# A GNN kernel on one core: the second edge layer's stages set further apart, and its sums per node made from bf16 parts

## The chip, the cores and the metric

The kernel runs on 1 core of one Trainium2 chip. The time is that of the device, in microseconds, from the first to the last instruction with what the launch adds around it; lower is better. TensorE (PE), VectorE (DVE), ScalarE (ACT), GpSimd (POOL) and the DMA queues, fed by SyncE (SP) and POOL, run side by side and meet through semaphores.

## The reference

Two layers of a graph network with 50000 nodes and 50000 edges, 64 features, f32. `dst` is sorted. Only the second layer is touched:

```python
x_i = x[idx_i]; x_j = x[idx_j]          # idx_i = dst, idx_j = src
msgs = mlp(concat([x_i, x_j], -1), mW1, mb1, mW2, mb2)   # 128 -> 128 -> 64, relu between
agg = segment_sum(msgs, idx_i, num_segments=50000)
out = mlp(concat([x, agg], -1), uW1, ub1, uW2, ub2)
```

The result is the layer's input plus `out`; `x` inside the layer is its layer-normed, rectified input, held in device memory as table `h1`.

## The kernel before

The program has six stages: preparation, node phase 0 (layer norm, first projection), the first edge layer, node phase 1 (layer norm, table `h1`), the second edge layer, node phase 2 (the update MLP). An edge layer cuts the edges, sorted by target, into 392 tiles of 128, and takes 4 tiles (G) as a group: 98 groups. The second edge layer has a near case, taken when the targets of every tile lie within 384 neighbouring nodes. It is the case that runs here; its code is `NearBuffers` and the five functions `near_*`.

For one group the near case does this, with names as the trace has them:

- SP (`near_sync`) loads `near_rel`, each edge's target relative to the tile's first node, and four windows of 384 rows of `h1`.
- POOL (`near_pool`, line 797) gathers the source rows with 4 indirect DMAs, once DVE has copied their numbers (`ids`, line 810).
- DVE (`near_vector`) compares `rel` with the window's numbers: 3 one-hot tiles `near_to_edge` (line 818).
- PE `find` (line 883): window by one-hot gives each edge's target row, transposed, in a bank; `turn` (lines 893, 895) transposes the gathered source rows into the other half of it.
- ACT (`near_scalar`) copies the bank out (`near_endsT`, line 860); PE `hidden` (line 905), ACT `relu` (line 866), PE `message` (line 913), DVE `bias` (line 833) give `near_msgs`, 128 edges by 4 tiles by 64, f32.
- DVE `to_node` (line 825) makes 4 one-hot tiles of 128 edges by 512 nodes, f32, and PE `sums` (line 926) multiplies them with the messages: 4 blocks of 128 nodes for each of 4 tiles, 16 f32 matmuls into 2 banks.
- DVE `add` (line 846) reads the tile's place in `agg_sb` into registers (`at_i`, line 837) and adds each tile's sums there, 4 additions. Each waits for the one before, since their places can overlap.

No scheduler sets the order. `rounds_of_blocks` writes it out for each engine: a list of (offset, part), where offset -3 means that in step n the part of group n-3 is done. The steps are unrolled before and after a loop whose body is 4 steps. DVE runs `[(0, ids), (0, to_edge), (-3, add), (-2, bias), (-2, to_node)]`, ACT `[(-2, relu), (-1, copy_ends)]`, PE `[(-3, sums), (-2, message), (-1, turn), (0, find), (-1, hidden)]`, SP and POOL their one part at offset 0. A waiting instruction holds back all that stands behind it on its engine. Buffers are double (one-hots, `endsT`, `hid`, `msgs`) or fourfold (what DMAs fill); `bank[2]` (hidden) and `bank[3]` (messages) are single.

The first edge layer's `EdgeBuffers` already splits f32 messages into three bf16 parts, which the change copies: lines 1215 and 1219 on ACT, 1153 and 1158 on DVE, sums on PE in line 1299.

## Time and profile before

| what | value |
|---|---|
| three runs | 2839.57, 2845.86 (median), 2850.22 us |
| the profiled execution: its own time | 2855.88 us |
| its span | 2853.8 us |
| busy share of the span | PE 67%, PE weight loads 58%, DVE 57%, ACT 27%, POOL 61% |
| mean granted TensorE clock | 0.71 |
| HBM traffic over the span | 100 GB/s |

The second edge layer's first DVE instruction starts at 1717.37 us and its last addition ends at 2617.2 us, so it takes 900 us of the span. The shares above are averages over stages with different limits; the views by window and the timeline show this stage alone. An f32 matmul has two records in the trace, a bf16 one has one. In a timeline row the bracket is the engine's idle time before the row, and what ended it.

### The profile page before, as it was taken

How to read it: one execution, taken by the hardware profiler on the slowest of the kernel's cores; microseconds unless marked ns; L12 is line 12 of the kernel's file. 1: busy time of each engine (PE TensorE's matmuls, PEld its weight loads, DVE VectorE, ACT ScalarE, POOL GpSimd, SP SyncE). 2: the span in 40 equal slices, each digit the busy share in tenths (PEclk: the TensorE clock that was granted, in tenths of full speed). 3: DMA queues.
4: the chain of work that ended last, by engine and by line, in shares of the span. 5: the costliest groups of instructions: out<-in, count | busy, mean ns of one | idle time of the engine just before them, and what ended most of it. 6: DMA issues, size and time to landing. Idle time of an engine off the chain costs nothing. (4 is left out here: it accounts for less than half of the span.)

```text
span 2853.8 us, 53759 instructions
## 1 busy us (share of the span) xinstructions
PE 1905.2 (67%) x14634; PEld 1646.2 (58%) x14634; DVE 1627.5 (57%) x5295; ACT 771.5 (27%) x2750; POOL 1728.4 (61%) x1398
## 2 busy tenths in 40 slices
PE   5877555455455445544550007999999999997998
PEld 3546554455445445544550006887888888886776
DVE  5877555555555555555551993555555555554454
ACT  2763222222222222222221231111111111111665
POOL 3667888888888888888885634444444444442232
PEclk6995555555555555555555557999999999998999
DMA  3766444444444444444432454332333333221665
GB/s 107 238 228 161 85 91 89 84 85 93 86 84 93 88 84 84 94 86 84 85 57 15 156 197 102 75 75 67 72 74 74 74 74 74 73 72 40 178 181 150
DMA packets 342553, 285.83 MB, mean 100 GB/s; under 512 B 144834, under 2 KB 260970, under 8 KB 342484
## 3 DMA queue, kind: packets, MB, share of 16 engines
q1 hardware_dynamic: 259028, 246.06, 29.3%
q0 software_dynamic: 81536, 38.61, 12.0%
q10 hardware_dynamic: 1920, 0.37, 0.1%
q8 instruction: 27, 0.44, 0.1%
q14 instruction: 42, 0.34, 0.0%
HBM read 219.53 MB, written 65.34 MB: 100 GB/s over the span
## 5 line engine op out<-in xcount | busy, mean ns | idle before, releaser
L1060 POOL DMA_INDIRECT x<-e_sums,e_to x392 | 621.8, 1586 | 127.9 <-issue 120.4
L797 POOL DMA_INDIRECT e_near_source<-h,e_near_ids x392 | 391.0, 997 | 492.2 <-DVE e_near_ids L810 396.2
L1299 PE MATMUL bank<-e_parts,e_same 128*128 128x64 bf16 x2940 | 172.8, 241 | 624.7 <-DVE e_parts L1158 624.7
L1045 POOL DMA_INDIRECT e_ends<-wh,e_ids x392 | 463.6, 1183 | 132.5 <-issue 99.0
L1251 PE MATMUL bank<-e_window,e_onehot 128*128 128x64 f32 x2352 | 525.3, 422 | 16.9 <-DMA e_window<-wh 16.9
L1299 PEld LDWEIGHTS bank<-e_parts,e_same 128*128 128x128 bf16 x2940 | 159.4, 130 | 640.7 <-issue 640.7
L1251 PEld LDWEIGHTS bank<-e_window,e_onehot 128*128 128x128 f32 x2352 | 511.8, 332 | 17.3 <-issue 17.3
L926 PEld LDWEIGHTS bank<-e_near_msgs,e_near_to_node 128*128 128x128 f32 x3136 | 363.9, 194 | 62.5 <-issue 46.2
L926 PE MATMUL bank<-e_near_msgs,e_near_to_node 128*128 128x64 f32 x3136 | 374.7, 278 | 29.0 <-DVE e_near_to_node L825 21.6
L1197 ACT ACTIVATE e_sq<-e_ends 128x64 f32<-128x64 f32 x784 | 188.7, 242 | 719.0 <-DMA e_ends<-wh,e_ids 711.3
L846 DVE TENSOR_TENSOR agg_sb<-bank,agg_sb 128x256 f32 x392 | 166.5, 425 | 322.6 <-PE bank L926 183.0
L883 PE MATMUL bank<-e_near_to_edge,e_near_window 128*64 128x128 f32 x2352 | 159.6, 287 | 198.7 <-DMA e_near_window<-h 195.2
L1122 DVE SCALAR_TENSOR_TENSOR e_prod<-e_ends 128x64 f32<-128x64 f32 x392 | 65.0, 221 | 337.5 <-DMA e_ends<-wh,e_ids 334.0
L883 PEld LDWEIGHTS bank<-e_near_to_edge,e_near_window 128*64 128x64 f32 x2352 | 134.4, 143 | 211.5 <-DVE e_near_to_edge L818 195.3
L860 ACT COPY e_near_endsT<-bank 128x512 f32<-128x512 f32 x98 | 57.4, 586 | 611.4 <-PE bank L893 587.4
L1106 DVE SCALAR_TENSOR_TENSOR e_same<-e_owners,e_ef,not_before 128x512 bf16<-128x512 f32 (+3 forms) x392 | 193.3, 548 | 7.3 <-DVE e_ef L1098 4.5
L1090 DVE TENSOR_TENSOR e_onehot<-e_targets,e_window_row 128x1536 f32<-128x1536 f32 x98 | 172.3, 1759 | 22.3 <-DMA e_targets<-ends 11.1
L1367 POOL TENSOR_TENSOR n_x<-n_x,ub_row 128x512 f32<-128x512 f32 x49 | 62.2, 1269 | 186.7 <-DMA n_x<-x 186.7
L501 POOL TENSOR_TENSOR n_xc<-n_x,n_mean 128x512 f32<-128x512 f32 x98 | 102.0, 1042 | 109.7 <-DVE n_mean L494 108.4
L825 DVE TENSOR_SCALAR e_near_to_node<-in_span,rel_col 128x512 f32<-128x512 f16 x392 | 163.5, 480 | 0.0
L1197 ACT ACTIVATION_READ_ACCUMULATOR e_sq<-e_ends 128x1 f32 x784 | 146.3, 187 | 0.0
L818 DVE TENSOR_SCALAR e_near_to_edge<-e_near_rel,in_window 128x512 f32<-128x512 f16 x294 | 125.0, 481 | 15.4 <-remote 10.6
(147 smaller groups left out, 2880.7 us busy)
## 6 DMA issues: line engine op xcount, KB each, us to landing
e_window<-wh SPq DMA_DIRECT2D x392, 96.0 KB
e_near_window<-h SPq DMA_DIRECT2D x392, 96.0 KB
e_owners<-ends SPq DMA_DIRECT2D x98, 256.0 KB
e_targets<-ends SPq DMA_DIRECT2D x98, 256.0 KB
n_x<-x SPq DMA_DIRECT2D x98, 256.0 KB, 3.1
n_x<-in_x_dram SPq DMA_DIRECT2D x49, 256.0 KB, 2.8
wh<-n_wh SPq DMA_DIRECT2D x49, 256.0 KB, 2.0
x<-n_x SPq DMA_DIRECT2D x49, 256.0 KB, 2.3
```

Of the source, the lines that this page charges most:

```text
L797: pool.indirect_dma_start(out=t.source[s][:, j, :], out_offset=None, in_=tabs["h1"], in_offset=bass.IndirectOffsetOnAxis(ap=t.ids[s][:, j: ...
L825: nc.vector.tensor_scalar(t.to_node[s % 2][:, j, :], c["in_span"][:], c["rel_col"][:, bass.ds(ESLOTS * k + s, 1), j:j + 1].rearrange("p a ...
L846: nc.vector.tensor_tensor(here, bank[4 + 2 * (s % 2) + j // 2][:, j % 2 * AB * D:(j % 2 + 1) * AB * D], here, ALU.add).then_inc(t.agg_read ...
L883: last = nc.tensor.matmul(bank[s % 2][half:half + D, j * P:(j + 1) * P], t.window[s][:, j, w, :], t.to_edge[s % 2][:, w, j * P:(j + 1) * P ...
L926: last = nc.tensor.matmul(to[:, at:at + D], t.to_node[s % 2][:, j, b * P:(b + 1) * P], t.msgs[s % 2][:, j, :], start=True, stop=True)
L1045: pool.indirect_dma_start(out=t.ends[s][:, j, at, :], out_offset=None, in_=gathered_tab, in_offset=bass.IndirectOffsetOnAxis(ap=t.ids[s][: ...
L1060: pool.indirect_dma_start(out=added_tab, out_offset=bass.IndirectOffsetOnAxis(ap=t.to[s][:, j:j + 1], axis=0), in_=t.sums[s][:, j, :], in_ ...
L1090: nc.vector.tensor_tensor(t.onehot[s][:], t.targets[s][:].rearrange("p (j e) -> p j e", e=P).unsqueeze(2).to_broadcast([P, G, WK, P]), t.w ...
L1106: nc.vector.scalar_tensor_tensor(t.same[s][:, same_block(j, j):same_block(j, G - 1) + 1, :].rearrange("p b i -> p (b i)"), t.owners[s][:, ...
L1197: nc.scalar.activation(t.sq[s][:, j, end, :], t.ends[s][:, j, end, :], ACT.Square, accum_out=t.norm2[s][:, j, end:end + 1]).then_inc(t.nor ...
L1251: last = nc.tensor.matmul(bank[s % 2][:, j * D:(j + 1) * D], onehot, window, start=w == 0, stop=w == WK - 1)
L1299: last = nc.tensor.matmul(bank[6 + s % 2][:, i * D:(i + 1) * D], t.same[s][:, same_block(j, i), :], t.parts[s][:, part, j, :], start=j == ...
```

## The change

It does two things in the near case of the second edge layer.

First, offsets: every part is set so that what it reads was made one step earlier (PE's parts read what DVE, ACT and the DMAs made in the preceding step, and the others read what PE made in the preceding step). The deepest lag grows from 3 to 10 steps. `to_edge`, `to_node` and `add` are cut into pieces that stand between other DVE work, `endsT` has 4 buffers, and the register load is a part of its own (`place`).

Second, the sums: `to_node` is written as bf16 (zeros and ones), `msgs` is split into three bf16 parts (`high` and `mid` on ACT, the differences `leave` and `low` on DVE), and each one-hot block is multiplied with the three parts, adding up in PSUM: 48 bf16 matmuls of 64 columns for 16 f32 ones. `turn` uses a plain matmul with the identity for all four tiles, where two of four were transposes.

```diff
@@ class NearBuffers
-        self.to_node = bufs("to_node", [P, G, SPAN], 2)
-        self.endsT, self.hid = bufs("endsT", [P, G * P], 2), bufs("hid", [P, G * P], 2)
-        self.msgs = bufs("msgs", [P, G, D], 2)
+        self.to_node = bufs("to_node", [P, G, SPAN], 2, BF16)
+        self.endsT, self.hid = bufs("endsT", [P, G * P]), bufs("hid", [P, G * P], 2)
+        self.msgs, self.left = bufs("msgs", [P, G, D], 2), bufs("left", [P, G, D], 2)
+        self.parts = bufs("parts", [P, 3, G, D], 2, BF16)
...
@@ near_vector
     def bias(s, k):
         dve.wait_ge(t.mlp_done, count(s, k, 0, ESLOTS))
-        if has(s, k, 2, ESLOTS):
-            dve.wait_ge(t.summed, 2 * count(s, k, 2, ESLOTS))
...
+    def leave(s, k):
+        dve.wait_ge(t.high_ready, count(s, k, 0, ESLOTS))
+        nc.vector.tensor_tensor(t.left[s % 2][:], t.msgs[s % 2][:], t.parts[s % 2][:, 0], ALU.subtract).then_inc(t.left_ready, 1)
+
+    def low(s, k):
+        dve.wait_ge(t.mid_ready, count(s, k, 0, ESLOTS))
+        nc.vector.tensor_tensor(t.parts[s % 2][:, 2], t.left[s % 2][:], t.parts[s % 2][:, 1], ALU.subtract).then_inc(t.low_ready, 1)
...
-    rounds_of_blocks(dve, [(0, ids), (0, to_edge), (-3, add), (-2, bias), (-2, to_node)], ESLOTS, GROUPS)
+    rounds_of_blocks(dve, [(-10, place), (-10, of(add, 0)), (-8, bias), (-10, of(add, 1)), (-8, of(to_node, 0)),
+                           (-10, of(add, 2)), (-8, leave), (-10, of(add, 3)), (-8, of(to_node, 2)), (0, ids), (-8, low),
+                           (-2, of(to_edge, 0)), (-2, of(to_edge, 1)), (-2, of(to_edge, 2))], ESLOTS, GROUPS)
@@ near_scalar
-        if has(s, k, 2, ESLOTS):
-            act.wait_ge(t.hid_done, count(s, k, 2, ESLOTS))
-        nc.scalar.copy(t.endsT[s % 2][:], bank[s % 2][:]).then_inc(t.endsT_ready, 1)
+        if has(s, k, ESLOTS, ESLOTS):
+            act.wait_ge(t.hid_done, count(s, k, ESLOTS, ESLOTS))
+        nc.scalar.copy(t.endsT[s][:], bank[s % 2][:]).then_inc(t.endsT_ready, 1)
...
-    rounds_of_blocks(act, [(-2, relu), (-1, copy_ends)], ESLOTS, GROUPS)
+    def high(s, k):
+        act.wait_ge(t.msgs_ready, count(s, k, 0, ESLOTS))
+        if has(s, k, 2, ESLOTS):
+            act.wait_ge(t.summed, 2 * count(s, k, 2, ESLOTS))
+        nc.scalar.copy(t.parts[s % 2][:, 0], t.msgs[s % 2][:]).then_inc(t.high_ready, 1)
+
+    def mid(s, k):
+        act.wait_ge(t.left_ready, count(s, k, 0, ESLOTS))
+        nc.scalar.copy(t.parts[s % 2][:, 1], t.left[s % 2][:]).then_inc(t.mid_ready, 1)
+
+    rounds_of_blocks(act, [(-6, relu), (-8, high), (-4, copy_ends), (-8, mid)], ESLOTS, GROUPS)
@@ near_tensor
-            if j % 2:
-                last = nc.tensor.transpose(bank[s % 2][0:D, j * P:(j + 1) * P], t.source[s][:, j, :], c["ident"][:])
-            else:
-                last = nc.tensor.matmul(bank[s % 2][D:2 * D, j * P:(j + 1) * P], t.source[s][:, j, :], c["ident"][:],
-                                        start=True, stop=True)
+            half = D - j % 2 * D
+            last = nc.tensor.matmul(bank[s % 2][half:half + D, j * P:(j + 1) * P], t.source[s][:, j, :], c["ident"][:],
+                                    start=True, stop=True)
...
         pe.wait_ge(t.to_node_ready, G * count(s, k, 0, ESLOTS))
-        pe.wait_ge(t.msgs_ready, count(s, k, 0, ESLOTS))
+        pe.wait_ge(t.high_ready, count(s, k, 0, ESLOTS))
+        pe.wait_ge(t.mid_ready, count(s, k, 0, ESLOTS))
+        pe.wait_ge(t.low_ready, count(s, k, 0, ESLOTS))
...
-                last = nc.tensor.matmul(to[:, at:at + D], t.to_node[s % 2][:, j, b * P:(b + 1) * P], t.msgs[s % 2][:, j, :],
-                                        start=True, stop=True)
+                for part in range(3):
+                    last = nc.tensor.matmul(to[:, at:at + D], t.to_node[s % 2][:, j, b * P:(b + 1) * P],
+                                            t.parts[s % 2][:, part, j, :], start=part == 0, stop=part == 2)
...
-    rounds_of_blocks(pe, [(-3, sums), (-2, message), (-1, turn), (0, find), (-1, hidden)], ESLOTS, GROUPS)
+    rounds_of_blocks(pe, [(-9, sums), (-3, find), (-3, turn), (-7, message), (-5, hidden)], ESLOTS, GROUPS)
```

How the order moves, at the places where DVE and PE wait for each other. DVE in the unrolled steps before the loop, one step of before (`ISA` rows take an address from a register and wait; L837 reads the places, L846 adds, L833 is `bias`, L825 `to_node`, L810 `ids`, L818 `to_edge`):

```order
L837 TENSOR_LOAD at_i
L846 ISA
L846 TENSOR_TENSOR agg_sb<-bank,agg_sb 128x256
L846 ISA
L846 TENSOR_TENSOR agg_sb<-bank,agg_sb 128x256
L846 ISA
L846 TENSOR_TENSOR agg_sb<-bank,agg_sb 128x256
L846 ISA
L846 TENSOR_TENSOR agg_sb<-bank,agg_sb 128x256
L833 TENSOR_TENSOR e_near_msgs<-bank,mb_row 128x256
L825 TENSOR_SCALAR e_near_to_node<-in_span,rel_col 128x512 x4
L810 COPY e_near_ids<-edge_i 128x4
```

and of the change (L858 adds, L827 is `to_node`, L838 `leave`, L842 `low`):

```order
L833 TENSOR_TENSOR e_near_msgs<-bank,mb_row 128x256
L858 ISA
L858 TENSOR_TENSOR agg_sb<-bank,agg_sb 128x256
L827 TENSOR_SCALAR e_near_to_node<-in_span,rel_col 128x512 x2
L858 ISA
L858 TENSOR_TENSOR agg_sb<-bank,agg_sb 128x256
L838 TENSOR_TENSOR e_near_left<-e_near_msgs,e_near_parts 128x256
L858 ISA
L858 TENSOR_TENSOR agg_sb<-bank,agg_sb 128x256
L827 TENSOR_SCALAR e_near_to_node<-in_span,rel_col 128x512 x2
L812 COPY e_near_ids<-edge_i 128x4
L842 TENSOR_TENSOR e_near_parts<-e_near_left,e_near_parts 128x256
```

The four additions stood together behind the register load; now a bias, two one-hots or a difference stand between any two, and `leave` and `low` are new.

PE, one step of before from `find` (L883, then L905 `hidden`, L926 `sums`, L913 `message`, L893 and L895 `turn`):

```order
L883 MATMUL bank<-e_near_to_edge,e_near_window 64x128 x12
L905 MATMUL bank<-e_near_endsT,mw 128x2x128
L905 MATMUL bank<-e_near_endsT,mw_odd 128x2x128
L926 MATMUL bank<-e_near_msgs,e_near_to_node 128x64 x16
L913 MATMUL bank<-mw,e_near_hid 128x64 x4
L895 MATMUL bank<-ident,e_near_source 64x128
L893 MATMUL bank<-ident,e_near_source 64x128
L895 MATMUL bank<-ident,e_near_source 64x128
L893 MATMUL bank<-ident,e_near_source 64x128
```

and of the change from `sums` (L953, then L909 `find`, L919 `turn`, L937 `message`, L929 `hidden`):

```order
L953 MATMUL bank<-e_near_parts,e_near_to_node 128x64 x48
L909 MATMUL bank<-e_near_to_edge,e_near_window 64x128 x12
L919 MATMUL bank<-ident,e_near_source 64x128 x4
L937 MATMUL bank<-mw,e_near_hid 128x64 x4
L929 MATMUL bank<-e_near_endsT,mw 128x2x128
L929 MATMUL bank<-e_near_endsT,mw_odd 128x2x128
L953 MATMUL bank<-e_near_parts,e_near_to_node 128x64 x48
```

`find` and `turn` moved ahead of `message` and lie two groups before the `hidden` of the same step (offsets -3 and -5), where the `turn` of before and the `hidden` behind it were of one group (-1 and -1); `sums` has three times the matmuls.

## Rows read from the trace of the kernel before

**Rows 1.** Windows by stage: span, width, busy per engine, clock, DMA share, GB/s

```profile
100.00:140.00 40.00, 34.84 (x175) 20.87 (x174) 36.34 (x64) 29.28 (x63) 29.02 (x25) 1.00 0.73 248
200.00:1440.00 1240.00, 651.86 (x5014) 634.57 (x5014) 697.66 (x3125) 329.98 (x1920) 1002.15 (x726) 0.50 0.45 93
2300.00:2600.00 300.00, 287.89 (x2512) 244.04 (x2508) 168.29 (x441) 43.27 (x68) 131.68 (x132) 0.99 0.28 67
```

**Rows 2.** Timeline of one step: start us, us, engine, line, what [idle before <-releaser]

```profile
2112.54 0.42 DVE L833 TENSOR_TENSOR e_near_msgs<-bank,mb_row 128x256 f32<-128x256 f32 x1 [0.41 <-remote]
...
2112.88 1.66 DVE L825 TENSOR_SCALAR e_near_to_node<-in_span,rel_col 128x512 f32<-128x512 f16 x4
...
2114.53 1.27 DVE L818 TENSOR_SCALAR e_near_to_edge<-e_near_rel,in_window 128x512 f32<-128x512 f16 x3
...
2114.68 3.78 PE L926 MATMUL bank<-e_near_msgs,e_near_to_node 128*128 128x64 f32 x32 [0.30 <-DVE e_near_to_node L825]
...
2116.81 0.98 DVE L846 TENSOR_TENSOR agg_sb<-bank,agg_sb 128x256 f32 x2 [1.01 <-issue]
...
2118.29 1.06 PE L913 MATMUL bank<-mw,e_near_hid 128*128 128x64 f32 x8
...
2119.28 0.43 PE L895 MATMUL bank<-ident,e_near_source 128*64 128x128 f32 x2
...
2120.06 0.98 DVE L846 TENSOR_TENSOR agg_sb<-bank,agg_sb 128x256 f32 x2 [2.27 <-PE bank L926]
...
2121.39 0.42 DVE L833 TENSOR_TENSOR e_near_msgs<-bank,mb_row 128x256 f32<-128x256 f32 x1 [0.34 <-remote]
```

**Rows 3.** Timeline, PE, two sums near the end of the phase

```profile
2586.73 3.68 PE L926 MATMUL bank<-e_near_msgs,e_near_to_node 128*128 128x64 f32 x32
...
2594.85 3.68 PE L926 MATMUL bank<-e_near_msgs,e_near_to_node 128*128 128x64 f32 x32
```

**Rows 4.** Timeline of the start of the phase

```profile
1717.37 0.17 DVE L810 COPY e_near_ids<-edge_i 128x4 int32<-128x4 int32 x1 [4.43 <-PEq L645]
...
1718.46 1.01 POOL L797 DMA_INDIRECT e_near_source<-h,e_near_ids  x1 [9.51 <-DVE e_near_ids L810]
...
1732.64 0.95 POOL L797 DMA_INDIRECT e_near_source<-h,e_near_ids  x1 [0.30 <-issue]
...
1739.21 1.97 PE L913 MATMUL bank<-mw,e_near_hid 128*128 128x64 f32 x8 [0.78 <-ACT e_near_hid L866]
...
1741.11 0.69 PE L895 MATMUL bank<-ident,e_near_source 128*64 128x128 f32 x2
...
1743.06 2.64 PE L883 MATMUL bank<-e_near_to_edge,e_near_window 128*64 128x128 f32 x24
```

**Rows 5.** Timeline, DVE, the last add of the phase

```profile
2616.24 0.98 DVE L846 TENSOR_TENSOR agg_sb<-bank,agg_sb 128x256 f32 x2 [2.43 <-PE bank L926]
```

**Rows 6.** Timeline of the first edge layer: bf16 sums, and its three-part split

```profile
799.94 1.63 PEld L1299 LDWEIGHTS bank<-e_parts,e_same 128*128 128x128 bf16 x30 [6.66 <-issue]
799.97 1.76 PE L1299 MATMUL bank<-e_parts,e_same 128*128 128x64 bf16 x30 [6.50 <-DVE e_parts L1158]
...
810.07 0.40 ACT L1215 CAST e_parts<-e_msgs 128x256 bf16<-128x256 f32 x1 [1.57 <-DVE e_msgs L1140]
810.51 0.42 DVE L1153 TENSOR_TENSOR e_left<-e_msgs,e_parts 128x256 f32<-128x256 f32 x1 [0.47 <-ACT e_parts L1215]
...
812.80 0.42 DVE L1158 TENSOR_TENSOR e_parts<-e_left,e_parts 128x256 bf16<-128x256 f32 x1
```

**Rows 7.** Timeline, DVE, a tensor_scalar of three columns

```profile
26.44 0.22 DVE L411 TENSOR_SCALAR mix<-cps,soft 128x3 f32<-128x3 f32 x1
```

**Rows 8.** POOL's gathers, line 797 in the whole trace: ns min/median/max

```profile
L797 POOL DMA_INDIRECT e_near_source<-h,e_near_ids x392: 946/952/1357, 1718.5 to 2591.2; - x196
```

**Rows 9.** Windows: PE nearly idle, then the granted clock

```profile
1978.00:1981.00 3.00, 0.75 (x5) 0.49 (x4) 0.42 (x1) 0.69 (x1) 0.95 (x1) 0.98 0.44 120
1981.00:1987.00 6.00, 6.00 (x34) 4.78 (x36) 4.54 (x12) 0.58 (x1) 1.03 (x1) 0.50 0.13 38
```

More of the change, by code:

```diff
@@ L811, in ids, with to_edge, to_node @@
                               ).then_inc(t.ids_ready, 1)
-    def to_edge(s, k):
-        dve.wait_ge(t.rel_in[s], 16 * (k + 1))
-        if has(s, k, 2, ESLOTS):
-            dve.wait_ge(t.found, count(s, k, 2, ESLOTS))
-        for w in range(WK):
-            nc.vector.tensor_scalar(t.to_edge[s % 2][:, w, :], t.rel[s][:], c["in_window"][:, w:w + 1], None,
-                                    ALU.is_equal).then_inc(t.to_edge_ready, 1)
-    def to_node(s, k):
-        if has(s, k, 2, ESLOTS):
+    def to_edge(s, k, w):
+        if w == 0:
+            dve.wait_ge(t.rel_in[s], 16 * (k + 1))
+            if has(s, k, 2, ESLOTS):
+                dve.wait_ge(t.found, count(s, k, 2, ESLOTS))
+        nc.vector.tensor_scalar(t.to_edge[s % 2][:, w, :], t.rel[s][:], c["in_window"][:, w:w + 1], None,
+                                ALU.is_equal).then_inc(t.to_edge_ready, 1)
+    def to_node(s, k, pair):
+        if pair == 0 and has(s, k, 2, ESLOTS):
             dve.wait_ge(t.summed, 2 * count(s, k, 2, ESLOTS))
-        for j in range(G):
+        for j in (pair, pair + 1):
             nc.vector.tensor_scalar(t.to_node[s % 2][:, j, :], c["in_span"][:],
@@ L830, in bias @@
         dve.wait_ge(t.mlp_done, count(s, k, 0, ESLOTS))
-        if has(s, k, 2, ESLOTS):
-            dve.wait_ge(t.summed, 2 * count(s, k, 2, ESLOTS))
         nc.vector.tensor_tensor(t.msgs[s % 2][:], bank[3][:, 0:G * D].rearrange("p (j d) -> p j d", d=D),
                                 c["mb2_row"][:, :].unsqueeze(1).to_broadcast([P, G, D]), ALU.add).then_inc(t.msgs_ready, 1)
-    def add(s, k):
-        _, at = nc.values_load_multi_w_load_instructions(
-            c["at_i"][0:1, bass.ds((ESLOTS * k + s) * G, G)], engines=(mybir.EngineType.DVE,), min_val=0,
-            max_val=LAST_AT * D, skip_runtime_bounds_check_because=CLAMPED)
-        for j in range(G):
-            if j % 2 == 0:
-                dve.wait_ge(t.summed, 2 * count(s, k, 1, ESLOTS) + j // 2 + 1)
-            if j > 0 or has(s, k, 1, ESLOTS):
-                dve.wait_ge(t.agg_ready, G * count(s, k, 1, ESLOTS) + j)
-            here = c["agg"][:, bass.ds(at[j], AB * D)]
-            nc.vector.tensor_tensor(here, bank[4 + 2 * (s % 2) + j // 2][:, j % 2 * AB * D:(j % 2 + 1) * AB * D], here,
-                                    ALU.add).then_inc(t.agg_ready, 1)
@@ new lines, in near_vector, with place, add @@
+    places = {}
+    def place(s, k):
+        places[s] = nc.values_load_multi_w_load_instructions(
+            c["at_i"][0:1, bass.ds((ESLOTS * k + s) * G, G)], engines=(mybir.EngineType.DVE,), min_val=0,
+            max_val=LAST_AT * D, skip_runtime_bounds_check_because=CLAMPED)[1]
+    def add(s, k, j):
+        if j % 2 == 0:
+            dve.wait_ge(t.summed, 2 * count(s, k, 1, ESLOTS) + j // 2 + 1)
+        if j > 0 or has(s, k, 1, ESLOTS):
+            dve.wait_ge(t.agg_ready, G * count(s, k, 1, ESLOTS) + j)
+        here = c["agg"][:, bass.ds(places[s][j], AB * D)]
+        sums = bank[4 + 2 * (s % 2) + j // 2][:, j % 2 * AB * D:(j % 2 + 1) * AB * D]
+        nc.vector.tensor_tensor(here, sums, here, ALU.add).then_inc(t.agg_ready, 1)
@@ L902, in hidden @@
             pe.wait_ge(t.hid_ready, count(s, k, 1, ESLOTS))
-        ends, to = (a.rearrange("p (j h e) -> p j h e", h=2, e=P) for a in (t.endsT[s % 2][:], bank[2][:]))
+        ends, to = (a.rearrange("p (j h e) -> p j h e", h=2, e=P) for a in (t.endsT[s][:], bank[2][:]))
         for half, weights in enumerate((c["mw1"], c["mw1_odd"])):
```

9 lines of the change are left out of this document (6 added, 3 removed).

## The prediction

> **What bounds the kernel now.** I read the windows by stage first, because the shares over the whole span mix stages with different limits. In the second edge layer PE is busy 288 of 300 us at a granted clock of 0.99, DVE 168, POOL 132, ACT 43, and the DMA engines 28% [rows 1]. So PE, or a loop through PE, sets the pace there. The timeline of one step shows which. From one L833 to the next DVE takes 8.85 us (2112.54 to 2121.39), and of these it idles 2.27 us behind PE's sums and 0.34 behind the message [rows 2]; PE's own row shows 0.30 of idle. Near the end of the stage, where nothing holds PE up, two sums start 8.12 us apart [rows 3]: that is PE's bare work for a group. The other 0.7 us of a step is the loop in which PE waits for ACT's copy and DVE's one-hots. The stage runs from 1717.37 [rows 4] to 2617.2 (2616.24 + 0.98) [rows 5], 900 us for 98 groups; 98 x 8.8 is 862, and the rest is the start, the end and a few stretches at half clock.
>
> **The bf16 sums on PE.** The 16 f32 matmuls go, with 3.61 us from their start to that of L913 (2114.68 to 2118.29) [rows 2]. 48 bf16 matmuls of the same shape come. The first edge layer has 30 of them in 1.76 us, loads hidden, so 0.059 us each, at a granted clock of 0.50 [rows 1, 6]. Does that halve at full clock? The f32 pieces halve nearly: `find` and `message` take 2.64 and 1.97 us at half clock [rows 4], and `message` 1.06 at full [rows 2]. With it, 48 x 0.030 is 1.4 us. If instead the issue of a load and a matmul sets the 0.054 us of its weight loads (1.63 / 30), it stays 2.6 us. These are the bounds; I take 1.4, since the row that changed clock, L913, followed it. PE's floor then goes from 8.12 to 5.9, or to 7.1 at the other bound. The Trainium skill (TensorE: Matmul & The Clock Gate, Back-to-back issue gap) gives a floor of about 25 ns for narrow matmuls, and 62 ns where the sequencer decodes each one. By the first the sums would be 1.2 us, by the second 3.0; the trace has 0.054 per pair, so the second doesn't hold here.
>
> **`turn` without transposes.** Now it takes 1.95 us at half clock (1741.11 to 1743.06). Its 8 matmul records have the form of `find`'s, which pass in 2.64 / 24 = 0.11 us each, two halves of a bank side by side [rows 4]. That would be 0.9, so 0 to 0.5 us are won at full clock. I take 0.3: PE at 5.6 us a group.
>
> **DVE.** Without its waits a step is 8.85 - 2.27 - 0.34 = 6.24 us [rows 2]. Added: `leave` and `low`, 0.42 us each [rows 6], but unwaited neighbours start 0.34 apart (2112.54 to 2112.88) [rows 2], so 0.68. Removed: the additions wait for each other. A pair takes 0.98 us; with other work between, four cost 4 x 0.34 = 1.36 where they cost 1.96, so -0.60. The register load keeps its place behind `to_edge`, with its gap of 1.01 us. The step becomes 6.32 us. What DVE waited for at PE is now a step old.
>
> `to_node` writes bf16 instead of f32. No row shows that form, fp16 in and bf16 out. As now, it starts every 0.40 us (1.66 us for four) [rows 2]. From below: a tensor_scalar of 3 columns takes 0.22 us [rows 7], so about 0.26 of the 0.48 us of one is streaming, and were that halved, four would save 0.5 us. I take no saving, as the nearest row is the operation itself, and keep 5.8 us as the other end.
>
> **ACT and POOL.** ACT gets two casts of 0.40 us [rows 6]; it is busy 43 of 300 us now, under 1.3 us a step, so 2.1 of 6.3. The chain bias, high, leave, mid, low lies inside one DVE step: `leave` ends about 2.6 us into it, mid is done 0.5 later even behind ACT's copy, and `low` stands at 3.7; additions and one-hots cover it. POOL needs 4 x (0.95 + 0.30) = 5.0 us a group, and the first gather, which runs beside DVE's one-hots, is longer, up to 1.36 [rows 4, 8]. If each took 0.2 us more, it is 5.8. It is hidden at 6.3, though with little room. The DMA engines' 28% becomes about 40%.
>
> **Start and end.** Full DVE steps begin only at step 9, and `ids` of group 8 waits for the gather of group 4: POOL made 3 groups in 15.1 us at the start (1718.46 to 1733.6) [rows 4], so this is 27 us, of which DVE's own work fills 12. That leaves 15 us. Some 4 us are lost in the drain, and 8 at the start where the clock is still at 0.50 and PE needs 11 us for a group (below). For stretches like the one at 1978 to 1987 [rows 9] I add 6.
>
> **The sum.** 98 x 6.32 = 619, + 15 + 4 + 8 + 6 = 652 us, where the stage takes 900: -248. The profiled execution took 2855.88 us (span 2853.8), which gives 2608. It lies 10 us above the median of the runs, 2845.86, so I forecast **2598 us**. The bound moves from PE to DVE. Node phases, the first layer and the gaps between stages stay. A measurement of this kernel can tell about 0.5%, 14 us, from no change.
>
> **Rivals.**
>
> *Faster one-hots (0.27).* By the second bound DVE needs 5.8 us, level with PE's 5.6 and POOL's 5.0 to 5.8. 98 x 0.52 = 51 us less: 2547. The Trainium skill (VectorE: DVE Perf Modes, What auto-detection actually checks) says that a one-source operation in SBUF takes four elements a cycle when every tensor is 16-bit, and two when one is f32. The 0.48 us now agrees with two (512 columns in 0.26 us of streaming). By that rule this rival is what happens, up to what DVE's other overheads take back.
>
> *PE stays the bound (0.15).* With the sums at 2.6 us, PE needs 6.6 to 7.1 us a group. At 7.0 it is 98 x 0.68 = 67 us more than forecast: 2665. For it: no row has a bf16 matmul at full clock. Against: the f32 ones scaled.
>
> *PE falls to the lower clock (0.05), slower than before.* With 0.7 us or more of idle in each step, the granted clock could drop to 1.2 GHz and stay. It happens: after a stretch of 3 us with PE busy 0.75, the next 6 us are granted 0.50 [rows 9], and the first edge layer spent 1240 us at 0.50 with PE busy 53% [rows 1]. At 1.2 GHz a group costs PE 2.8 (sums, 48 x 0.059) + 1.97 + 1.95 + 2.64 + about 1.5 for `hidden` = 10.9 us. 98 x 10.9 + 27 = 1095 us against 900: 3041. It decides from 8.9 us a group ((900 - 27) / 98), so if about two thirds of the stage ran so. Against it: node phase 0 holds 1.00 with PE busy 34.84 of 40 us, a tenth idle or more in short pieces [rows 1]. The change leaves idle pieces of about 0.7 us, and if the clock falls PE becomes fully busy, as from 1981 to 1987 [rows 9]; now it came back each time, as the 0.99 over 300 us shows [rows 1].
>
> *The new distances don't free DVE (0.03).* If a part still waited for one of its own step, for instance `low` for `mid`, or `message` for the single bank of `bias`, a step would stay near 8 us. PE's 8.12 gone, I price it at 7.8: 98 x 1.5 = 145 more, 2743. By the offsets no such wait is left but `message` behind `bias`, which ends under 1 us into a step.
>
> **Chances and range.** The forecast's own case has 0.50. From the cases: faster by over 0.5% 0.94, within 0.5% 0.01, slower 0.05. The range takes in the first three cases with their ends: below, the faster one-hots with nothing given back, 2547 less the 12 us of my allowances, 2535; above, PE at 7.1 us with the start a little longer, 2690. About 0.15 is left outside.
>
> **What would show it.** In the profile after: the new sums at 48 in about 1.4 us; `leave`, `low` at 0.42 and the casts at 0.40; DVE busy above 85% in the stage with one gap of 1.0 us a step in front of the first addition, and no waits for PE; L833 6.3 us apart; the granted clock near 1.00; POOL busy 60% or more there. Wrong: `to_node` well under 0.40 apart (then the first rival); bf16 matmuls at 0.05 (the second); clock 0.50 in the stage (the third); DVE rows with idle released by PE or ACT (the fourth).

## The result and the profile after

The changed kernel takes 2895.36 us, median of 10 runs (2875.32 to 2921.68); the kernel before takes 2845.73 (2838.73 to 2850.22) in the runs beside it. The ratio is 1.018, 95% interval 1.015 to 1.022: **slower by 1.8%** (whether by 2% is open), where I forecast 2598 and gave slower a chance of 0.05. One run of the changed kernel, 2921.68 us, was slow and is left out of the ratio. The profiled execution spans 2909.3 us at a mean granted clock of 0.672, before 2853.8 at 0.710.

First windows of the changed kernel, as in [rows 1]: the first layer, the second edge layer, and four short stretches of it that I come back to (window in us, width, then busy us of PE, PE's weight loads, DVE, ACT and POOL with their instructions, granted clock, DMA share, GB/s):

```profile
200.00:1440.00 1240.00, 647.23 (x4986) 631.77 (x4986) 698.33 (x3139) 328.15 (x1931) 1002.77 (x725) 0.50 0.45 92
2300.00:2600.00 300.00, 213.79 (x2754) 180.97 (x2754) 146.93 (x450) 56.20 (x120) 121.89 (x123) 0.80 0.28 66
...
2086.00:2091.20 5.20, 5.20 (x93) 4.78 (x93) 4.77 (x16) 1.87 (x4) 1.11 (x2) 1.00 0.30 84
2093.00:2101.00 8.00, 1.73 (x10) 0.85 (x11) 2.65 (x9) 0.58 (x2) 5.34 (x6) 0.81 0.20 42
2101.40:2104.50 3.10, 3.10 (x30) 3.02 (x31) 0.42 (x1) 0.00 (x0) 0.00 (x0) 0.50 0.00 0
2104.50:2110.00 5.50, 5.50 (x98) 5.07 (x96) 3.50 (x12) 1.87 (x4) 0.00 (x0) 0.98 0.34 95
```

The first layer is as it was. In the second edge layer PE is now busy 214 of 300 us instead of 288, at a clock of 0.80 instead of 0.99, and no engine is busy in its place: DVE does 147, POOL 122. 123 gathers are 31 groups in 300 us, 9.8 us each. The stage runs from 1713.38 (first copy of the ids) to 2672.8 (last addition, 2671.81 + 0.98): 959 us, before 900, forecast 652.

PE's timeline of the changed kernel shows one group that goes well and then one that doesn't (start us, us, engine, line, what, count [idle before <-releaser]):

```profile
2086.25 1.56 PE L953 MATMUL bank<-e_near_parts,e_near_to_node 128*128 128x64 bf16 x48
2087.75 1.53 PE L909 MATMUL bank<-e_near_to_edge,e_near_window 128*64 128x128 f32 x24
2089.11 0.61 PE L919 MATMUL bank<-ident,e_near_source 128*64 128x128 f32 x8
...
2091.51 1.30 PE L953 MATMUL bank<-e_near_parts,e_near_to_node 128*128 128x64 bf16 x36
2093.37 0.19 PE L953 MATMUL bank<-e_near_parts,e_near_to_node 128*128 128x64 bf16 x1 [0.56 <-issue]
2094.12 0.19 PE L953 MATMUL bank<-e_near_parts,e_near_to_node 128*128 128x64 bf16 x1 [0.56 <-issue]
...
2101.29 0.27 PE L953 MATMUL bank<-e_near_parts,e_near_to_node 128*128 128x64 bf16 x2 [1.08 <-issue]
2101.49 2.83 PE L909 MATMUL bank<-e_near_to_edge,e_near_window 128*64 128x128 f32 x24
2104.11 0.92 PE L919 MATMUL bank<-ident,e_near_source 128*64 128x128 f32 x8
...
2106.82 1.56 PE L953 MATMUL bank<-e_near_parts,e_near_to_node 128*128 128x64 bf16 x48
```

From 2086.25 to 2091.51 a whole group passes in 5.26 us, less than the 5.6 of my sum. After 36 of the next 48 pairs (a weight load and its matmul) the stream breaks off. Single pairs follow, 0.7 us or twice that apart, until 2101.5. The releaser is "issue": PE waits for no semaphore that the profile shows. I read it as its next instruction not being there, and call that **starved** in what follows. The reading is mine: the trace shows the idle time and that no semaphore ended it, not a missing instruction. Then `find` and `turn` take 2.83 and 0.92 us instead of 1.53 and 0.61. The four short windows above say why. After a stretch in which PE does 1.7 us of work in 8, the granted clock is 0.50 (1.2 GHz) for the next 3 us, and back near 1.00 (2.4 GHz) after them. The pattern repeats every 20.57 us (sums at 2086.25 and 2106.82), two groups: 2 x 5.26 of work, 8.5 us of starving, 1.5 of `find` and `turn` at half clock. That is the whole 20.5.

Not every group goes like this. If gathers less than 0.75 us apart count as one **run of gathers**, the stage has 30 runs of eight and 28 of four; before it had 89 of four, three of seven and one of twelve.

What is special about 2093? POOL's timeline, the first and the last of the eight gathers of that stretch, with 0.30 us between any two of them:

```profile
2089.79 1.07 POOL L799 DMA_INDIRECT e_near_source<-h,e_near_ids  x1 [10.40 <-PE bank L919]
...
2098.91 0.95 POOL L799 DMA_INDIRECT e_near_source<-h,e_near_ids  x1 [0.30 <-issue]
```

PE is starved 3 us after POOL begins this run, and recovers 1.4 us after its end at 2099.86. The stretch of [rows 9], which I had put down as a small allowance, looks like the same thing: there too it stands near the end of a long run, the seven gathers from 1970.13 to 1979.04 in the kernel before:

```profile
1974.52 3.43 PE L926 MATMUL bank<-e_near_msgs,e_near_to_node 128*128 128x64 f32 x28
1978.09 0.95 POOL L797 DMA_INDIRECT e_near_source<-h,e_near_ids  x1 [0.30 <-issue]
```

Over the stage the waits of the changed kernel read:

```profile
PE bank L953 <- issue: 192.8, 282, 1.3
DVE e_near_msgs L833 <- PE bank L937: 183.0, 48, 9.8
```

(us in total, times, longest). DVE, which was to be the bound, waits 183 us for PE.

### The profile page after: what moved, and what is told of

Same layout as the page of the kernel before. It is cut to its first block and busy times, and to the rows that moved or that the text cites. A ratio compares the mean times of both kernels' runs of the same rounds, so it can differ in the third digit from the quotient of the medians.

```text
span 2909.3 us, 57899 instructions
## 1 busy us (share of the span) xinstructions
PE 1744.4 (60%) x16398; PEld 1514.8 (52%) x16398; DVE 1620.3 (56%) x5491; ACT 831.2 (29%) x2946; POOL 1727.8 (59%) x1398
## 5 line engine op out<-in xcount | busy, mean ns | idle before, releaser
L909 PE MATMUL bank<-e_near_to_edge,e_near_window 128*64 128x128 f32 x2352 | 221.3, 335 | 240.0 <-DMA e_near_window<-h 195.4
L953 PE MATMUL bank<-e_near_parts,e_near_to_node 128*128 128x64 bf16 x4704 | 218.4, 198 | 198.0 <-issue 192.8
L909 PEld LDWEIGHTS bank<-e_near_to_edge,e_near_window 128*64 128x64 f32 x2352 | 175.6, 170 | 267.7 <-issue 262.8
L953 PEld LDWEIGHTS bank<-e_near_parts,e_near_to_node 128*128 128x128 bf16 x4704 | 182.9, 101 | 241.7 <-issue 223.6
L882 ACT ACTIVATE e_near_hid<-bank,mb_col 128x512 f32<-128x512 f32 x98 | 67.4, 688 | 734.5 <-PE bank L929 533.5
L858 DVE TENSOR_TENSOR agg_sb<-bank,agg_sb 128x256 f32 x392 | 163.2, 416 | 156.3 <-remote 88.9
L833 DVE TENSOR_TENSOR e_near_msgs<-bank,mb_row 128x256 f32<-128x256 f32 x98 | 41.5, 424 | 245.0 <-PE bank L937 184.4
```

Source lines behind the costliest of these rows:

```text
L858: nc.vector.tensor_tensor(here, sums, here, ALU.add).then_inc(t.agg_ready, 1)
L909: last = nc.tensor.matmul(bank[s % 2][half:half + D, j * P:(j + 1) * P], t.window[s][:, j, w, :], t.to_edge[s % 2][:, w, j * P:(j + 1) * P ...
L953: last = nc.tensor.matmul(to[:, at:at + D], t.to_node[s % 2][:, j, b * P:(b + 1) * P], t.parts[s % 2][:, part, j, :], start=part == 0, sto ...
```

## The experiments

**Theory G:** while POOL issues indirect gathers, PE's instructions arrive at about one pair per 0.7 us; until that shows, PE lives on a **stock** of pairs that it had when the run began. (A pair is one record of a weight load and one of a matmul, so an f32 matmul counts as two pairs.) The rivals are that the 48 short pairs themselves outrun the supply (I), that the traffic of the transfers (M) or POOL's being busy (S) is to blame, that the new distances are (D), or that only the clock costs time (C). Each ratio below is to the kernel before on the same chip, with its 95% interval.

### Half the gathers: half_gather

```diff
-        for j in range(G):
+        for j in range(0, G, 2):
             pool.indirect_dma_start(out=t.source[s][:, j, :], ...
```

> The changed kernel, with two of the four source gathers of each group left out (the odd tiles take the rows of the even ones). PE's instructions, the sums and DVE's step stay as they are. Theory G (PE is starved of instructions while POOL issues gathers without a break, because each stretch of 8.7 us in which PE gets one pair per 0.71 us lies beside 8 gathers in a row and ends about 1.4 us after the last): POOL works 2.5 us of each step and pauses, PE's starved stretches go from 77 to under 10, steps stay near 5.3 us, the stage takes about 98 x 5.4 + 20 = 550 us and the kernel about 2500. Theory I (48 pairs of bf16 matmuls in 1.5 us draw PE's instructions faster than they are supplied, whatever POOL does): the starved stretches stay, 2850 to 2900. Theory C (the clock alone costs the time): with the same idle pieces the clock toggles as before and the time stays above 2800.

Measured: 2516.32 us, 0.889 (0.887 to 0.891). PE and POOL in its timeline:

```profile
2102.65 1.06 POOL L799 DMA_INDIRECT e_near_source<-h,e_near_ids  x1 [4.23 <-PE bank L919]
...
2103.64 1.33 PE L953 MATMUL bank<-e_near_parts,e_near_to_node 128*128 128x64 bf16 x40
...
2104.02 0.95 POOL L799 DMA_INDIRECT e_near_source<-h,e_near_ids  x1 [0.30 <-issue]
...
2105.46 0.41 PE L953 MATMUL bank<-e_near_parts,e_near_to_node 128*128 128x64 bf16 x8 [0.49 <-issue]
```

A run of two gathers leaves one gap of half a microsecond, in the sums of every second group, and little else. Such gaps are about 40 in the stage, not under ten as I had expected, but the time is G's. The same 92 pairs a group, and the ratio falls from 1.018 to 0.889. I falls, and C, which had put this run above 2800. It leaves out half of the gathers, so what it computes is wrong and its time alone counts.

### No indirect gathers: plain_source, and POOL busy with something else

```diff
+        sp.dma_start(t.source[s][:].rearrange("p j d -> p (j d)"), rows_of(tabs["h1"], 0, G)).then_inc(t.source_in[s], 16)
-            pool.indirect_dma_start(...)
```

> The changed kernel, with the source rows loaded by SP in one plain transfer a group (the same rows each time, and DVE's copy of the ids left out) instead of POOL's four indirect gathers. The bytes stay, the indirect descriptors and POOL's work go. Theory G: no starved stretches, about 2480 to 2520. Theory M (what starves PE is the traffic of the transfers, not POOL's issuing): they stay, above 2750. Theory I: they stay, 2850 to 2900.

It computes with the wrong source rows, as do the three kernels after it, which are built on it.

Measured: 2482.36 us, 0.877 (0.875 to 0.879). Its windows and two of PE's sums:

```profile
2000.00:2200.00 200.00, 200.00 (x3509) 184.13 (x3506) 181.12 (x536) 71.26 (x153) 0.00 (x0) 1.00 0.45 125
```

```profile
2102.99 1.56 PE L939 MATMUL bank<-e_near_parts,e_near_to_node 128*128 128x64 bf16 x48
...
2108.25 1.56 PE L939 MATMUL bank<-e_near_parts,e_near_to_node 128*128 128x64 bf16 x48
```

PE is busy all the time, at a clock of 1.00, with 5.26 us a group, while the DMA engines are busier (0.45) than in the changed kernel (0.28). The bytes as such don't starve it: M falls, as far as bytes go.

Then two runs in which POOL fills a buffer instead:

```diff
+        for j in range(G):
+            nc.gpsimd.memset(t.scratch[j][:], 0.0).then_inc(t.ids_ready, 1)
```

> The run plain_source, with POOL filling a scratch buffer (four fills of 1280 f32 columns a step, each as long as a gather) beside it. Theory S (POOL being busy, by its traffic to SBUF, starves PE): starved stretches come back, above 2750. Theory G (the indirect descriptors do): none, within 2% of plain_source, 2480 to 2530, a little longer where DVE's operations are slowed beside POOL's.

Measured: 2583.13 us, 0.908 (0.905 to 0.910), over two executions: 53 us above G's range, far below S's. From 2000 to 2300 us PE is idle only behind DVE. The fills had 768 columns here, not the 1280 of the text, and four took 3.34 us, not 5. So a second one with 1280:

> As pool_memset, whose fills had 768 columns and took 3.3 us a step for four, not the 5 us of a run of gathers: now 1280 columns, 1.3 to 1.4 us each by 0.84 us for 768, so POOL works 5.4 us of a step of about 6.3 without a break, longer than any run of four gathers. Theory S (POOL's being busy starves PE once it lasts long enough): single pairs at 0.7 us come back, above 2700. Theory G (only the indirect gathers do): none; DVE's operations are slowed for longer than in pool_memset, 2600 to 2680.

Measured: 2740.11 us, 0.963 (0.962 to 0.965), above G's 2600 to 2680 and inside S's "above 2700", so by its time alone it counts for S. The trace of pool_memset_long decides otherwise, first its timeline (POOL and PE), then groups of DVE's instructions by line (count | busy us, mean ns | idle before):

```profile
2101.95 5.05 POOL L803 MEMSET e_near_scratch<- 128x1280 f32 x4 [3.14 <-PE bank L916]
...
2105.08 1.57 PE L950 MATMUL bank<-e_near_parts,e_near_to_node 128*128 128x64 bf16 x48 [1.43 <-DVE e_near_parts L839]
```

```profile
L824 DVE TENSOR_SCALAR e_near_to_node<-in_span,rel_col 128x512 bf16<-128x512 f16 x148 | 115.0, 816 | 0.0
L817 DVE TENSOR_SCALAR e_near_to_edge<-e_near_rel,in_window 128x512 f32<-128x512 f16 x112 | 108.5, 1021 | 0.0
```

All 48 pairs stand in one piece in the middle of the fills, and what PE waits for is DVE; in the whole stage PE has no idle piece of 0.4 us or more put down to "issue". DVE's one-hots take 816 and 1021 ns on average beside POOL's fills, where they take 360 and 481 in the changed kernel; DVE is busy 300 of 300 us. POOL's work slows DVE here, and doesn't starve PE. S falls, and what I had not priced is how much DVE slows.

### Gathers that nobody needs: tiny_gather

plain_source again, with POOL's four gathers a group back, each fetching one f32 per partition:

```diff
+            pool.indirect_dma_start(
+                out=t.scratch[s][:, j, :], out_offset=None, in_=tabs["h1"].rearrange("r (d a) -> (r d) a", a=1),
```

> The run plain_source (source rows by SP), with POOL issuing its four indirect gathers a step again, but of one f32 number per partition, into a buffer that nothing reads. 1/64 of the bytes, all of the descriptors, and nobody waits for the data. Theory G (the issuing of indirect descriptors starves PE): the starved stretches of 8 us beside runs of eight are back although nothing needs these gathers; above 2750, about the changed kernel's 2895. Theory L (PE was late because it waited for gathered data, and the single pairs were an effect of that): as plain_source, 2480 to 2510.

Measured: 2891.32 us, 1.022 (1.020 to 1.025): 409 us more than plain_source, and the time of the changed kernel. POOL and PE in its timeline:

```profile
2105.46 1.06 POOL L802 DMA_INDIRECT e_near_scratch<-h,e_near_ids  x1 [10.43 <-PE bank L922]
...
2107.18 1.30 PE L956 MATMUL bank<-e_near_parts,e_near_to_node 128*128 128x64 bf16 x36
2109.03 0.19 PE L956 MATMUL bank<-e_near_parts,e_near_to_node 128*128 128x64 bf16 x1 [0.55 <-issue]
...
2114.59 0.95 POOL L802 DMA_INDIRECT e_near_scratch<-h,e_near_ids  x1 [0.30 <-issue]
...
2116.87 2.84 PE L912 MATMUL bank<-e_near_to_edge,e_near_window 128*64 128x128 f32 x24 [1.04 <-issue]
```

The same 36 pairs and then single ones, the same 2.84 us of `find` at half clock, although PE waits for none of this data and 1/64 of it moves. So PE was not late for want of gathered rows (L falls), and the gathers starve PE whatever they fetch. This is the run that shows G. What it does not separate is POOL's writing of the descriptors from their carrying out: the gathers' DMA queue has as many packets here as in the changed kernel (both from 2000 to 2300 us: packets, MB, share of 16 engines; tiny_gather, then the changed kernel):

```profile
q0 software_dynamic: 3859, 0.07, 1.0%
q0 software_dynamic: 3712, 3.81, 7.0%
```

### Sums and distances apart: two_parts, f32_sums

```diff
-                for part in range(3):
+                for part in range(2):
```

> The changed kernel, with the third part left out of the sums on PE (DVE still makes it): 32 instead of 48 pairs of matmuls a group. Theory G: PE's share of a step is shorter by 0.5 us but POOL's rhythm is the same, so the starved stretches stay at 7 to 9 us each and the time within 2% of the changed kernel, 2840 to 2900. Theory I: with a third less of these instructions the stretches get rarer or shorter in that proportion, 2700 to 2780.

Measured: 2856.19 us, 1.008 (1.005 to 1.011); the changed kernel stands at 1.018. Sixteen pairs less buy 1%, as G had it, so the number of pairs in the sums is not what the time follows.

f32_sums takes the parts, the casts and the bf16 one-hots back out and keeps the distances:

```diff
-                                            t.parts[s % 2][:, part, j, :], start=part == 0, stop=part == 2)
+                                        t.msgs[s % 2][:, j, :], start=True, stop=True)
```

> The new distances alone: one-hot, messages and sums in f32 as before, no parts and no casts, everything else as in the changed kernel. PE needs 5.6 - 1.4 + 3.6 = 7.8 us a group, DVE about 5.4, POOL 5.0. Theory G: POOL pauses 2.8 us in each step, so PE is starved as rarely as before the change; the stage takes 98 x 7.9 + 30 = 800 us, the kernel 2745 to 2765. Theory I: as G. Theory D (the new distances themselves, under which DVE and ACT touch more buffers at once, starve PE): starved stretches as in the changed kernel, 2850 or more.

Measured: 2897.51 us, 1.022 (1.018 to 1.026): a miss for G as I had put it, 140 us over. The new distances alone are thus as slow as the whole change (1.022 and 1.018). Windows of f32_sums (same columns):

```profile
2103.00:2109.00 6.00, 3.69 (x37) 2.52 (x37) 1.02 (x3) 0.00 (x0) 4.53 (x5) 1.00 0.14 27
2109.00:2119.50 10.50, 9.82 (x44) 9.49 (x44) 4.78 (x13) 1.16 (x2) 3.03 (x3) 0.53 0.28 59
```

POOL does pause between groups here, but not always: 22 times in the stage's 98 steps two groups of gathers run together, eight in a row. PE is starved at their end (and beside only one of the 45 runs of four), and for the next 10 us it is granted 0.53; one sum then takes 6.93 us instead of 3.68. Why POOL's groups join I can only argue: a late step makes the next ones early, and the early ones bring the groups together again. Whether D has a part in it was for the next pair to say.

### Pacing POOL: paced_f32, paced

```diff
-            pool.wait_ge(t.turned, count(s, k, ESLOTS, ESLOTS))
+            pool.wait_ge(t.turned, count(s, k, ESLOTS - 1, ESLOTS))
```

The gather of a group waits one `turn` more, so that no two groups run together.

> The new distances with the f32 sums (as in the run f32_sums), and the gathers paced as in the run paced. Theory G with a stock: runs of four gathers lay beside up to 55 pairs there and starved nothing, only the runs of eight did. With one run of four per step the starved stretches go, the clock holds at 1.00 and a step is PE's 7.9 us: the stage takes about 805 us, the kernel 2730 to 2760. Rival (the distances themselves starve PE): 2880 to 2900 as f32_sums.

Measured: 2753.35 us, 0.967 (0.965 to 0.970), as G had it. D falls: the same distances, one wait more, and the ratio goes from 1.022 to 0.967. PE's timeline of one step, and the windows:

```profile
2106.95 3.68 PE L933 MATMUL bank<-e_near_msgs,e_near_to_node 128*128 128x64 f32 x32
2110.56 0.98 PE L892 MATMUL bank<-e_near_to_edge,e_near_window 128*64 128x128 f32 x13
2111.74 0.77 PE L892 MATMUL bank<-e_near_to_edge,e_near_window 128*64 128x128 f32 x10 [0.20 <-issue]
...
2114.84 2.34 PE L933 MATMUL bank<-e_near_msgs,e_near_to_node 128*128 128x64 f32 x20
```

```profile
2300.00:2500.00 200.00, 194.91 (x1939) 181.51 (x1937) 120.57 (x325) 29.77 (x51) 90.30 (x89) 1.00 0.28 70
```

Steps of 7.89 us with a gap of 0.20, at a clock of 1.00. So here the new distances are worth 3.3%, once no runs join.

> The changed kernel, with the gather of a group waiting for the turn of the third group before it instead of the fourth, so that POOL issues one group of four gathers per step and never eight in a row. Theory G with a stock (from the start of a run of gathers PE gets through about 45 pairs, then one per 0.7 us until about 1 us after the last): a run of four still outlasts the stock, which loses 2.5 to 3 us a step as beside the runs of four in the changed kernel, but the clock may hold: 98 x 8.3 + 30 = 840 us for the stage, the kernel about 2790 to 2830 by its own profile. If only runs of eight did harm: steps of 5.6 us, about 2530. If the distance of gathers doesn't matter: 2890.

Measured: 2934.71 us, 1.031 (1.029 to 1.033), over 100 us past what G gave. The timeline of paced, POOL and PE:

```profile
2104.62 0.95 POOL L799 DMA_INDIRECT e_near_source<-h,e_near_ids  x1 [5.19 <-issue]
...
2105.60 1.33 PE L953 MATMUL bank<-e_near_parts,e_near_to_node 128*128 128x64 bf16 x40
...
2110.72 2.83 PE L909 MATMUL bank<-e_near_to_edge,e_near_window 128*64 128x128 f32 x24
```

The run of four now begins just before the sums, so PE's fastest stretch falls into it. The stock is gone after 40 of their pairs and PE is starved for 3.6 us, then 1.3 go to `find` at half clock: 5.3 + 3.6 + 1.3 = 10.2 us, in nearly every step (2105.60 to 2115.86). With the same wait on POOL the f32 sums are 6% faster than the bf16 ones (0.967 and 1.031): their pairs are slow, so a run of four ends before the stock does. I had sized the loss by runs that happened to lie earlier and had left the clock out.

### Where the runs stand: after_sums, split, split_sums

after_sums puts the copy of the ids first in DVE's step and starts the run when the sums end; split and split_sums also hold the third gather until a message is done.

```diff
+        if has(s, k, 9, ESLOTS):
+            pool.wait_ge(t.summed, 2 * count(s, k, 9, ESLOTS))
...
+            if j == 2 and has(s, k, 7, ESLOTS):
+                pool.wait_ge(t.mlp_done, count(s, k, 7, ESLOTS))
```

> The changed kernel, with the copy of the ids first in DVE's step and the gather of a group waiting for the sums of the ninth group before, so that POOL's run of four starts when PE's 48 pairs are over. Theory G with a stock: the run lies beside find, turn, message and hidden, 44 pairs in 4.1 us, which is what the stock holds; PE is starved only in the first pairs of the next sums, about 1.7 us, and a step takes 7.2 to 7.7 us instead of paced's 10.25: the kernel 2700 to 2750. If the place of the run doesn't matter: as paced, 2935.

> The changed kernel, with the third and fourth gather of a group held until PE has finished the message of the seventh group before, so that POOL issues two gathers, pauses, and issues two more. Theory G with a stock: each run of two is outlasted by the stock, so the starved stretches shrink to one pair of 0.7 us now and then, as in the run half_gather; steps of 5.6 to 6.5 us, the kernel 2540 to 2640, faster than both. Against it: POOL's pauses are at most 0.6 us in a step of 5.6 us, and if the stock isn't refilled in them, PE is starved until it is, at 7 to 8.5 us a step: 2690 to 2830.

> As after_sums, with the third and fourth gather held until the message of the seventh group before, as in the run split: two runs of two, one from the end of the sums, one from the end of the message. Theory G with a stock: the first lies beside 32 pairs and starves nothing, the second beside 4 + 48, which costs one or two pairs of 0.7 us. Split had pauses of 0.3 to 0.7 us between some of its runs and lost 1.5 us in every second step; here both pauses are kept by a wait: 6.2 to 6.8 us a step, the kernel 2610 to 2680. If all that counts is POOL's share of the step: as split, 2715.

Measured: after_sums 2721.32, 0.961 (0.959 to 0.963), as G had it; split 2715.14, 0.954 (0.952 to 0.956); split_sums 2704.53, 0.956 (0.954 to 0.958). The same gathers and the same arithmetic as paced, about 7% apart by where the run stands. Both splits miss G's range. Split (2540 to 2640) came out in the range I had given for pauses too short to refill the stock, 2690 to 2830; split_sums (2610 to 2680) came out 25 us above, near the 2715 of the case in which only POOL's share counts. With steps this short POOL, at 5.0 us of work, soon has no pause to keep: in one stretch of split five gathers ran together, from 2109.42 to 2115.84, and PE was starved once more. The intervals of the two overlap, so neither is shown to be the better one.

### Number or time: two_parts_sums, two_parts_split

Both leave out the third part altogether, on DVE and on PE, so they sum less exact messages.

> As after_sums, with the third part left out altogether (not made by DVE, not summed by PE): 32 pairs in the sums, 76 a step. Theory N (a number of pairs lasts: about 45 from the start of the run, then one per 0.7 us until 0.8 us after its end): find, turn, message and hidden are 44 pairs as before, PE is starved at the start of the sums until 5.8 us after the end of the last ones, and the 30 pairs left take 1 us: 6.5 to 7.0 us a step, 0.5 less than after_sums, the kernel 2640 to 2685. Theory T (a time of some 2.5 us lasts, whatever is issued): no gain, 2700 to 2725.

> As split_sums, without the third part: two runs of two gathers a step, 76 pairs. Theory N: the second run lies beside 4 + 32 pairs, under the stock, and the first beside 32, so nothing is starved once both pauses are kept, and POOL's 5 us and DVE's 4.9 set a step of 5.6 to 6.0 us: the kernel 2560 to 2610. If a pause of under a microsecond doesn't refill the stock: as split_sums or 0.5 us a step better, 2655 to 2700.

Measured: two_parts_sums 2669.8 us, 0.944 (0.942 to 0.947); two_parts_split 2636.15, 0.932 (0.929 to 0.934). The first is what N gave (2640 to 2685) and not what T did. From the first gather of a run to the first gap the rows have 48 pairs in 3.0 us in the changed kernel (8 + 4 + 36), 44 in half_gather and in paced (4 + 40), and, in paced_f32 with its slow f32 pairs, 49 in 5.6 us (4 + 32 + 13, with a run that starts at 2105.98). The times differ by more than two, the numbers hardly: in these runs what lasts is nearer to a number of pairs than to a time. It is no constant, though. In slow streams of f32 pairs with longer runs it was more: 62 to 70 pairs in 7.0 to 7.9 us in the three runs of seven of the kernel before, 53 or more in the runs of eight of f32_sums (median 57, in 6.2 us). A stock of 44 to 49 with one pair per 0.7 us doesn't give that; what fills it meanwhile is open.

The second came out between the 2560 to 2610 of N and the 2655 to 2700 of its other case: POOL's two halves joined into a run of four in most steps (79 runs of four, 24 of two), as from 2103.07 to 2108.11, and PE was starved for some 2 us at the end of it.

### The kernel before, with more gathers: before_more

```diff
+        for j in range(2):
+            pool.indirect_dma_start(out=t.scratch[s][:, j, :], ...
```

> The kernel before, with two more indirect gathers a group, of one f32 number per partition into a buffer that nothing reads. POOL then works 7.5 of a step's 8.8 us, still less than PE. Theory G with a stock: the run of six lies beside 6.5/8.1 of PE's 74 pairs, about 60, more than the stock plus what trickles, so PE is starved for 1 to 2 us in each step and the clock may fall: 2900 to 3050. Rival (the effect belongs to the new order or the bf16 sums): POOL is hidden, and the time stays within 1% of the kernel before, 2830 to 2860.

Measured: 3109.6 us, 1.100 (1.096 to 1.104), above even what G gave (2900 to 3050). POOL has 7.5 us of work in a step of 8.8, is no bound, and the kernel loses 281 us: the effect doesn't need the new order or the bf16 sums. `turn` waits for the added gathers too, but PE waited for them only once, 4.4 us. Windows of before_more (same columns), the last over 300 us:

```profile
2102.20:2109.70 7.50, 7.50 (x41) 5.80 (x41) 4.11 (x11) 0.58 (x1) 4.99 (x5) 0.50 0.07 13
2110.50:2114.60 4.10, 3.99 (x35) 3.84 (x33) 0.00 (x0) 0.69 (x1) 3.12 (x4) 1.00 0.42 112
2114.60:2115.70 1.10, 0.03 (x1) 0.19 (x1) 0.00 (x0) 0.00 (x0) 0.00 (x0) 1.00 0.05 16
2115.70:2121.50 5.80, 5.79 (x40) 4.54 (x40) 4.87 (x13) 0.58 (x1) 0.54 (x1) 0.71 0.07 20
2000.00:2300.00 300.00, 269.88 (x1877) 232.88 (x1873) 126.25 (x334) 33.09 (x52) 152.36 (x156) 0.78 0.23 56
```

Here PE is starved for one pair of 1.1 us, but it is granted 0.50 and 0.71 in the stretches around, and the step shown takes 11.1 us. PE waits 53 us for "issue" in the whole execution. Its busy time per group grows from 287.89 / 33 = 8.7 us [rows 1] to 269.88 / 26 = 10.4 (2000 to 2300 us, 156 gathers in sixes), which is 1.7 of the 2.4 us by which a group gets longer (300 / 26 - 300 / 33). So the half clock takes the larger part of the 281: what C said, as a second part of the price. That the starved pieces bring the clock down in this run is not shown: before the 0.50 from 2102.2 on, PE's longest idle piece since 2090 was 0.95 us, and that one is put down to DVE's one-hots.

## Why the prediction was wrong

By its own steps:

- **The bf16 sums**, 1.4 us: 1.50 from their start to that of `find` (2086.25 to 2087.75), at a clock of 1.00. Right, at 0.031 us per pair, and not the 2.6 us of the other bound.
- **`turn` and PE's floor**, 5.6 us: 5.26. Right, a little high.
- **DVE**, 6.32 us: about 4.8 (busy 181.12 of 200 us in plain_source, at 5.26 a step, without the 0.16 us of the ids). Wrong by two terms. The one-hots are the faster rival's. And the register load's gap of 1.01 us, which I left standing, is gone; the timeline of DVE in the changed kernel:

```profile
2108.79 0.61 DVE L827 TENSOR_SCALAR e_near_to_node<-in_span,rel_col 128x512 bf16<-128x512 f16 x2
2109.31 0.16 DVE L812 COPY e_near_ids<-edge_i 128x4 int32 x1
...
2109.72 1.27 DVE L820 TENSOR_SCALAR e_near_to_edge<-e_near_rel,in_window 128x512 f32<-128x512 f16 x3
2110.90 0.42 DVE L858 TENSOR_TENSOR agg_sb<-bank,agg_sb 128x256 f32 x1
```

Two one-hots take 0.61 us, and the next instruction starts 0.52 after the first of them (2109.31), so they start about 0.26 apart, where it was 0.40 [rows 2]. The Trainium skill's rule for all-16-bit tensors (VectorE: DVE Perf Modes, What auto-detection actually checks) said so, and this trace agrees with it. The addition follows `to_edge` without a gap.
- **The bound**, without gathers, is PE and not DVE. The changed order then gives 2482 us, 0.877 of the kernel before; of 2846 that is 2496, about 100 less than my forecast. So the gain that I had summed was there to be had, less what POOL's gathers cost.
- **POOL**, "hidden at 6.3, though with little room": the step that failed, together with the 6 us "for stretches like the one at 1978 to 1987". I asked whether POOL's 5.0 us fit into a step, and not what PE does while POOL works. [Rows 9] had the answer in it: one starved stretch and 6 us at 0.50. I added about its price once. But before, POOL paused 3.8 us between two groups in nearly every step of 8.8. In the changed kernel POOL's share has not grown (122 of 300 us, before 132), but much of its work stands in runs of eight with pauses of about 10 us behind them, and even the runs of four now lie beside pairs that pass faster: PE is starved in 25 of the 28. So the stretch became the rule: 98 groups wait 193 us for "issue" in the sums alone, and `find` and `turn` lose 1.5 us to the half clock after each long run. That is most of the 307 us by which the stage (959 us) is longer than forecast (652).
- **The rival with the clock** (0.05, 3041) had the right sign and half of the mechanism. It let the clock fall by idle pieces of 0.7 us and stay down. What happened is that PE was starved for 8.5 us in every 20.5, and the clock fell behind that and came back each time. Its counter-argument, that PE would be fully busy again, even held, for the stretches at 0.50.

The range, 2535 to 2690, took in every price of the operations and none of the way in which they disturb each other.

What stays open: through what POOL's descriptors hold up PE's instructions. The Trainium skill (Runtime: NRT & Kernel Launch, Instruction fetch mechanics) says that the sequencer of each engine fetches its instructions ahead, by a DMA queue of its own, and that this is mostly hidden. No run here shows that queue at work inside the loops, and where the gathers run it isn't hidden, if that is the path. The numbers behind it are the stock, 44 to 49 pairs in most of the rows shown, and one pair per 0.7 us. That the clock alone, with PE never starved, would cost as much wasn't tried. Nor is it shown why the new distances let POOL's groups join, where the order of before kept them apart.

## What to carry to other kernels

When a change shortens a loop that has indirect gathers beside it, look at POOL's pauses and not only at its share: count how many matmul pairs PE issues from the start of a run of gathers to its end. Here, beside runs of two to eight gathers, 44 to 49 went well where pairs were fast, 53 to 70 where they were slow and the run long, and the next came at 0.7 us each until 0.5 to 1.5 us after the run. Begin the run where PE's instructions are few and long, and never let two groups' gathers join; in this kernel one wait on POOL was worth 5% (paced_f32 against f32_sums). An allowance for a rare stretch should be asked for its cause, and whether the change makes that cause common.

The best version here with all three parts is split_sums or split, 4.5% faster than the kernel before and 6% than the changed one (0.955 / 1.018); without the third part, two_parts_split is 6.8% faster than before.

## What was unexpected of the hardware

- Indirect gathers on POOL leave PE idle with no semaphore to wait for, whatever the gathers fetch: 4 B or 256 B per row, 2891 and 2895 us.
- POOL's fills slow DVE's one-source operations, 816 ns instead of 360, while DVE's two-source f32 additions keep their 409 to 416.
- In pool_memset_long PE was idle about a third of the time, in pieces of up to 1.4 us, and the granted clock stayed at 1.00:

```profile
2000.00:2300.00 300.00, 203.32 (x3417) 176.54 (x3414) 300.00 (x519) 73.36 (x148) 186.78 (x150) 1.00 0.30 81
```

In before_more it was 0.78 on average over the same 300 us, 0.50 in stretches, with PE busy 90% of the time (269.88 of 300 us). Idle time as such doesn't tell what the clock will do.
